# Moving one of VectorE's adds into the cross terms on GpSimd

**Trace summary.** One profiled execution on the slowest core, in us unless ns is written; L12 is line 12 of the kernel. 1 busy time (PEld: TensorE's weight loads), 2 busy tenths in 40 slices (PEclk: granted clock), 3 DMA queues, 4 the chain that ended last, 5 costly groups with the idle time before them and its releaser, 6 DMA issues. The chain is left out here.

```text
span 467.7 us, 6563 instructions
## 1 busy us (share of the span) xinstructions
PE 359.3 (77%) x1436; PEld 197.2 (42%) x1436; DVE 403.6 (86%) x1252; ACT 370.1 (79%) x610; POOL 340.8 (73%) x305
## 2 busy tenths in 40 slices
PE   0475585989969698978799696968688788966775
PEld 0232142463726254443546262534435263625354
DVE  6935968999899989898799999998799999999752
ACT  1487879898888989888889889888889898872531
POOL 3839498869787878788597978787697969795010
PEclk9987787897999998999979999999999998999999
DMA  4273202020202030110202040201102040200001
GB/s 127 69 193 107 69 0 69 0 67 3 67 0 69 1 76 17 37 31 1 69 0 68 0 90 1 67 0 41 29 0 68 0 90 1 67 0 1 22 24 45
DMA packets 10848, 19.71 MB, mean 42 GB/s; under 512 B 1816, under 2 KB 7101, under 8 KB 10819
## 3 DMA queue, kind: packets, MB, share of 16 engines
q1 hardware_dynamic: 10818, 19.43, 16.6%
HBM read 4.74 MB, written 1.05 MB: 12 GB/s over the span
## 5 line engine op out<-in xcount | busy, mean ns | idle before, releaser
L463 PE MATMUL ps_rot<-h,w_fc 128*128 128x512 f32 x128 | 72.4, 672 | 34.8 <-ACT h L565 33.1
L496 PEld LDWEIGHTS ps_out<-w_mlp,hidden 128*128 128x128 f32 x512 | 59.7, 192 | 4.7 <-issue 4.3
L496 PE MATMUL ps_out<-w_mlp,hidden 128*128 (+1 forms) x512 | 59.7, 275 | 0.0
L445 PE MATMUL ps_rot<-h,w_qkv 128*128 128x512 f32 x96 | 53.2, 670 | 6.3 <-ACT h L565 5.5
L565 ACT ACTIVATE hidden<-ps_rot,par_fc 128x512 f32<-128x512 f32 x64 | 43.4, 681 | 16.0 <-PE ps_rot L463 15.7
L452 PE MATMUL ps_rot<-h_diff,w_qkv 128*128 128x512 f32 x96 | 50.3, 631 | 5.9 <-ACT quat L565 2.5
L1048 POOL TENSOR_TENSOR var_eps<-meanvar,eps_tile 128x4 f32<-128x4 f32 x36 | 7.4, 206 | 60.2 <-DVE meanvar L769 54.2
L597 ACT ACTIVATE normed<-x_stream,shift,rstd 128x128 f32<-128x128 f32 x112 | 45.9, 487 | 3.8 <-POOL shift L1056 3.8
L463 PEld LDWEIGHTS ps_rot<-h,w_fc 128*128 128x128 f32 x128 | 22.5, 206 | 61.1 <-ACT h L565 36.4
L393 PE MATMUL ps_rot<-const,normed 128*128 128x128 f32 x128 | 20.6, 285 | 34.7 <-ACT normed L597 34.7
L484 PE MATMUL ps_spec<-triple,neg_hartley 128*128 128x512 f32 x96 | 47.3, 631 | 0.0
(11 more groups left out here) (135 smaller groups left out, 936.2 us busy)
## 6 DMA issues: line engine op xcount, KB each, us to landing
quat<-quat SPq DMA_DIRECT2D x16, 720.0 KB
x_in<-in_L_attn_x_dram SPq DMA_DIRECT2D x4, 256.0 KB, 5.3
w_fc<-in_L_attn_fc_w_dram SPq DMA_DIRECT2D x4, 256.0 KB, 5.1
x_stream<-x_norm SPq DMA_DIRECT2D x4, 256.0 KB, 5.0
out_dram<-result SPq DMA_DIRECT2D x4, 256.0 KB, 2.3
w_qkv_raw<-in_L_attn_attn_w_dram SPq DMA_DIRECT2D x1, 768.0 KB, 4.9
quat<-quat SPq DMA_DIRECT2D x16, 48.0 KB
const<-shape_constants_dram SPq DMA_DIRECT2D x1, 400.0 KB, 4.8
```

Source lines behind the costliest of these rows:

```text
L445: pe.matmul(bank(name, n), w_qkv[:, j], h1[:, :], start=True, stop=True).then_inc(s[name + "_ps"], 1)
L463: pe.matmul(bank(name, n), w_fc[:, k * P:(k + 1) * P], h2[:, :], start=True, stop=True).then_inc(s[name + "_ps"], 1)
L496: last = pe.matmul(ps_out[:, i * E:(i + 1) * E], lhs(k, i), w, start=False, stop=(k == len(pieces) - 1), skip_group_check=True)
```

**Timings so far.**

| | us |
|---|---|
| median of 3 runs | 466.83 (466.55 to 468.0) |
| the profiled execution | 469.51 |
| its span in the profile | 467.7 |
| VectorE busy | 403.6 (86%) |
| ScalarE busy | 370.1 (79%) |
| TensorE matmul busy | 359.3 (77%) |
| GpSimd busy | 340.8 (73%) |

**Reference program.**

```python
def _to_quaternion(x):
    p1 = jnp.diff(x, axis=1, prepend=x[:, :1])
    p2 = jnp.roll(x, 1, axis=2)
    p3 = jnp.cos(x)
    return jnp.stack([x, p1, p2, p3], axis=-1)

def _hamilton(a, b):
    ...
    return jnp.stack([a0 * b0 - a1 * b1 - a2 * b2 - a3 * b3, a0 * b1 + a1 * b0 + a2 * b3 - a3 * b2, a0 * b2 - a1 * b3 + a2 * b0 + a3 * b1, a0 * b3 + a1 * b2 - a2 * b1 + a3 * b0], axis=-1)
...
qk = _hamilton(_to_quaternion(q), _to_quaternion(k))
qkv_p = _hamilton(qk, _to_quaternion(v))
```

**Modification.** In c2 and c3, the products with b0 (`prod_20`) were added to `ps_c` by VectorE on their own, and the cross terms with b1 (`cross`) later. Now GpSimd adds `prod_20` to `cross`, in two instructions over 512 columns, behind a wait for the subtractions, and VectorE adds only the one sum. The buffer `prod_20` is given free by the semaphore `crossed`, which now counts the adds.

```diff
-            def c23_second(n):
-
-                dve.wait_ge(s["c23a_r"], n.through())
-                dve.wait_ge(s["p20_r"], n.through())
-                tt(ps_c[:, 2:4], ps_c[:, 2:4], prod_20[:, :], ALU.add).then_inc(s["c23b_r"], 1)
-
...
             def c23_last(n):
 
-                dve.wait_ge(s["c23b_r"], n.through())
+                dve.wait_ge(s["c23a_r"], n.through())
                 dve.wait_ge(s["crossed"], n.through())
                 tt(ps_c[:, 2:4], ps_c[:, 2:4], cross[:, :], ALU.add).then_inc(s["c23_made"], 1)
...
                 at(4, c1_third)
-                at(4, c23_second)
                 at(4, c1_last)
...
             def times_b0(n):
                 a, b = pair(n)
-                ready(n, "c23b_r")
+                ready(n, "crossed")
...
                 tt(cross[:, 0], cross_b[:, 1], cross_a[:, 1], ALU.subtract)
-                tt(cross[:, 1], cross_a[:, 0], cross_b[:, 0], ALU.subtract).then_inc(s["crossed"], 1)
+                tt(cross[:, 1], cross_a[:, 0], cross_b[:, 0], ALU.subtract).then_inc(s["cross_raw"], 1)
+                pool.wait_ge(s["cross_raw"], n.through())
+                pool.wait_ge(s["p20_r"], n.through())
+                tt(cross[:, 0], cross[:, 0], prod_20[:, 0], ALU.add)
+                tt(cross[:, 1], cross[:, 1], prod_20[:, 1], ALU.add).then_inc(s["crossed"], 1)
```

More of the change, by code:

```diff
@@ L260, in build @@
             "diffed turned rounded fraced cosined par_ln1_r par_qkv_r par_ln2_r par_fc_r wqkv_sb xhat_sb "
-            "placed p00_r p11_r sq23_raw sq23_r p20_r p23_r c1c_r crossa_r crossb_r crossed c23a_r c0a_r c1a_r c1b_r c23b_r "
+            "placed p00_r p11_r sq23_raw sq23_r p20_r p23_r c1c_r crossa_r crossb_r cross_raw crossed c23a_r c0a_r c1a_r c1b_r  "
             "c0_made c1_made c23_made tripled spec_ps filter_sb attn_ps x_mid mlp_ps x_ready resulted"
```

**Predicted.** VectorE is fullest, but each turn also waits for the projection through ScalarE and TensorE. VectorE's saving near zero and GpSimd's overrun in some 13 turns gave about 2 us more: 468.8 us, range 465.5 to 472.5.

**Effect.** Slower: a run takes 1.1% more time than it did.

The kernel became slower: 472.09 us median (471.26 to 475.58, 6 runs) against 467.33 us (466.29 to 469.02, 6 runs), a ratio of 1.0111 with a 95% interval of 1.0074 to 1.0149. The profiled execution took 471.73 us; its span is 469.9 us.

A forecast was written before the change was run, and what follows sets the result against it.

The forecast's parts named there:

- VectorE's saving would turn into waiting: Before each attention add: the wait for the projection grows by what is saved (1.22 us a turn), steady-turn gain near zero.
- the adds overrun GpSimd's gap: After GpSimd's cross terms: adds of 2.5 to 2.6 us against idle gaps of 1.97 and 2.52 us, overrunning 0 to 0.6 us.
- the overrun reaches VectorE through the squares: After the gap: delayed squares delay VectorE's whole-turns operation, ending 1.6 us after them, then products, next projection and next turn.
- the last sum's wait for the adds: VectorE's sum of c2 and c3 with the cross terms: started about 0.5 us after the adds would end, so no problem.
- the overrun of some 13 full turns: Summed GpSimd overrun: 0 to 0.6 us a turn, about 0.15 to 0.2 us on average, hence about 2 us more.
- start and end add little: Outside the some 13 full turns: the kernel's start and end were to add little to the about 2 us; no size given.

**Why the direction was right and the size too small.**

**Main cause of the outcome.** The change costs 4.8 us (467.33 to 472.09 us) in two main parts, of which each was taken out by itself, and together. With the two adds off GpSimd the changed kernel took 468.73 us, 3.4 us less. With a one-element fill where VectorE's add had stood, which puts VectorE's loop back to where it began, it took 469.91 us, 2.2 us less. With both, it took 466.75 us, 0.8 us under the kernel before (467.51 us in that comparison). So: about 3.2 us for GpSimd's longer list, 2.2 us for a longer instruction fetch at the two jumps of VectorE's loop, less 0.8 us that VectorE's saving is worth, 4.6 us in all. That both parts are there is clear of the noise; the size of each is good to some 1 to 2 us, an estimate from the intervals of the ratios (1.0074 to 1.0149 for the change, 1.0034 to 1.0070 with the fill, 1.0009 to 1.0057 without the adds, 0.9958 to 1.0001 with both).

**That VectorE's saving would turn into waiting** was right. It lost 14.7 us of work, and its wait for the projection grew by 14.0 us (13.6 to 27.6). The projection hangs on ScalarE and TensorE, which the change doesn't touch. The 0.8 us that the saving is worth had been put at nothing, and nothing lies just inside its interval.

**That the adds overrun GpSimd's gap, and that the overrun reaches VectorE through the squares**, was right, and the term was somewhat small: 0 to 0.6 us a turn, about 2 us, was forecast. The gap is GpSimd's wait for VectorE's statistics; behind it come GpSimd's squares, and beside them runs VectorE's whole-turns operation, a subtraction over 1,536 columns. With and without the adds (the fill in both), the traces have this operation end 0 to 0.84 us apart in a turn, 2.5 us over the eleven turns from the fourth to the fourteenth, and the times differ by 3.2 us. The two worst turns, 0.82 and 0.84 us, are the ones that follow a jump of VectorE's loop. There GpSimd's wait for the statistics can be the smallest: it was 1.71 us in one of them before the change, where the forecast had seen nothing under 1.97 us. With another 1.27 us of GpSimd's work left out of the same list, the adds still in it, the time went from 2.4 us over its kernel before (469.91 us) to 0.7 us over its own (467.61 us beside 466.89), and each steady turn was as short as without the adds. So in these turns it is the sum of the list that counts, and what was added to it isn't the point.

The link from the squares to VectorE shows in the whole-turns operation itself: in these eleven turns it took 1.74 us where no squares were running when it started, and 3.2 to 3.9 us where they were, then ending some 1.6 us after them; GpSimd's sum behind the squares in turn took 2.66 us where the whole-turns operation was still running, 1.27 us where it was not. In the first turn without the adds the operation started 0.08 us ahead of the squares: it took its 1.74 us, and the squares took 3.88 us in place of 2.36. One holds the other up for a whole instruction. The Trainium skill, page "SBUF — State Buffer", section "SBUF: two separate sides", says that VectorE and GpSimd share one pair of ports under an exclusive lock, taken among others by a VectorE instruction with two inputs in SBUF against a GpSimd instruction that reads SBUF, so that the one that comes second waits out the other's instruction; the trace agrees, with the 1.74 and 3.2 us of this operation, whose two inputs lie in SBUF.

**That the last sum's wait for the adds "is not the problem"** held for the turn it was read from, but not for every turn. In the first turn of the kernel with the fill that sum waited 0.49 us for the adds, so the squares came ahead of the whole-turns operation, which took 3.70 us in place of 1.74, and the next attention add came 2.1 us later than without the adds. The profiled execution of the change itself doesn't have this, so it may be no part of the 4.8 us; it may be part of the 3.2 us.

**The step that failed was the sum: the overrun of some 13 full turns, "start and end add little", and nothing else in it.** It had no term for the fetch of instructions, which made 2.2 us of the 4.8; the overrun itself measured 3.2 us in place of 2. VectorE stood idle at each of the two jumps back to the start of its hardware loop, waiting for no semaphore, already before the change (2.78 and 2.82 us); after it the two stretches were 3.61 and 3.58 us, and the whole-turns operation behind them ended 1.0 to 1.1 us later after the attention add than before, both turns together 2.1 us. The records of the transfers show one block of 8,192 bytes fetched at each jump before, and two after; they don't name the engine, and it is by their time that these are taken for VectorE's. With the fill only in the four turns ahead of the loop, so that the loop's work and length stayed those of the changed kernel, the stretches were 2.82 and 2.75 us with one block each, and the time was 470.48 us, with an interval (1.0042 to 1.0094) that overlaps the change's. By the trace, what matters is thus where the loop begins. That its start now lies so close to the end of a block that the next one is needed at once is argued from this; it wasn't seen directly. The Trainium skill, page "Runtime: NRT & Kernel Launch", section "Instruction fetch mechanics", says that a taken branch to instructions outside the window at hand must wait for them to be fetched; the 2.78 us with a fetch in the middle agree.

**What stays open.** Of the adds' 3.2 us, some 1.5 us weren't returned by the shorter list, each kernel taken against the kernel before beside it. The 2.1 us of the first turn may be among them, but only single executions were profiled. Part of either cost may also come through TensorE's clock, which no run held fixed: the mean granted clock was 0.932 to 0.944 in the six runs of the change, 0.941 to 0.963 in 29 runs of the kernel before, and with the fill ahead of the loop alone three runs at 0.935 took 1.8 to 2.9 us longer than four at 0.942 to 0.947.

**What to carry to other kernels.**

Work moved from one engine into another's gap is priced at the gap of every turn, not at the mean: 2.54 us of adds fitted a gap of 2.52 us at a cost of 0.03 us, and cost 0.8 us where it was 1.71. Price too what a short wait can do to the order of two engines that hold each other up: 0.49 us of it cost 2.1 us in one turn here. The engine that gave up the work gains nothing if a wait for a third engine stands right behind it. And where an engine's program has a loop, taking instructions out ahead of it can lengthen the jump: compare the idle time without a semaphore at the jump in both traces first, since a one-element fill in each turn gave back 2.2 us of 4.8 here.

**What was not expected of the hardware.**

Between the end of VectorE's last instruction before its loop's jump and the first one after, 2.75 to 2.82 us passed with one block of instructions fetched, 3.58 to 3.61 us with two. In both cases VectorE went on 1.7 to 1.8 us after the last block had landed, so the fetch itself (some 0.5 us) is the smaller part of the stretch. Where two were asked for 0.45 us apart, the second took 1,029 ns in place of about 0.5 us.
